# Second batch's matrix formed between the first y tiles, the first batch's by blocks, and slot arithmetic regrouped

## The edit

On TensorE the first batch's matrix is formed block by block (`m_first(i)`: one bank finished before the next), so that VectorE and ScalarE can scale and split block 0 while block 1 is formed. Of the second batch's matrix only the part k = 0 comes ahead of the y tiles; the parts k = 1, 2, 3 follow tiles 0, 1 and 2. The rows of the first three tiles get buffers of their own (`rows0`, `hx0`, `u0`). The shared weights' low halves are made in four pieces behind tiles 0 to 3, no longer in six behind tiles 5 to 15. In the slot stage the arithmetic is cut in other pieces, and the part that gives the experts' numbers follows `slots()`. In the expert loop VectorE multiplies the gate factors later.

```diff
-            m_matmul(0, (0,))
+            m_first(0)
             weighted_sums(NT - 1)
-            m_matmul(0, (1,))
+            m_first(1)
             misc("a1")
-            m_matmul(0, (2, 3))
+            m_first(2)
+            m_first(3)
             pe.wait_ge(misc_read, len(MISC))
             h_matmul()
-            m_matmul(1)
+            m_second(0)
...
             for t in range(NT):
                 y_matmul(t)
+                if t < DC - 1:
+                    m_second(t + 1)
...
+            def m_first(i):
+
+                for k in range(DC):
+                    pe.wait_ge(swq_lo, k + 1)
+                    last = m_part(0, i, k)
+                    if i == DC - 1:
+                        last.then_inc(mk_mm, 1)
+                if i < DC - 1:
                     last.then_inc(mk_mm, 1)
+
+            def m_second(k):
+
+                pe.wait_ge(swq_lo, DC + k + 1)
+                for i in range(DC):
+                    if k == 0 and i >= 2:
+                        pe.wait_ge(m32_ready, i - 1)
+                    last = m_part(1, i, k)
+                last.then_inc(mk_mm, 1)
...
             dve.wait_ge(ga_in, 16)
-            dve.wait_ge(swq_lo, B * DC)
-            for i in range(DC):
-                m_block(0, i)
-            for i in range(DC):
-                m_block_lo(0, i)
+            for b in range(B):
+                link(dve.tensor_tensor(bc_g[:, b, :], bc_c[:, b, :], bc_ga[:, b, :], ALU.mult))
+            dve.scalar_tensor_tensor(nm1[:, :], mv1[:, :, 0], -1.0, rs[:, 0, :], ALU.mult, ALU.mult)
+            dve.reciprocal(std1[:, :], rs[:, 0, :]).then_inc(st_ready, 1)
+            dve.wait_ge(st_ready, 1)
+            m_block(0, 0)
+            y_factors()
+            m_block_lo(0, 0)
+            m_block(0, 1)
+            read_misc("a1")
+            m_block_lo(0, 1)
+            m_block(0, 2)
+            scaled_q_lo(1, 0)
+            m_block_lo(0, 2)
+            for k in range(1, DC):
+                scaled_q_lo(1, k)
+            m_block(0, 3)
+            m_block_lo(0, 3)
             dve.wait_ge(bout_in, 16)
             y_bias()
...
+                if t < DC:
+                    shared_in_lo(t)
                 if t in Y_CHUNKS:
                     s_mul_of(0, Y_CHUNKS[t])
-                if t in SHARED_LO:
-                    shared_in_lo(SHARED_LO[t])
...
                     if g == 1 and m < NS - 1:
-                        (slot_counts, slot_entries, slot_ranks)[m - 2]()
+                        if m == 2:
+                            slot_counts()
+                            expert_order()
+                        elif m == 3:
+                            slot_entries()
+                            row_ranks()
+                        else:
+                            row_entries()
...
                 if g == 1:
                     slots()
+                    entry_experts()
...
+            def gathered(of, to):
+
+                link(dve.tensor_tensor(upto[:, 1:3, :, :], oh[:, :, :, :], of, ALU.mult))
+                link(dve.tensor_reduce(to[:, :, :, 0], upto[:, 1:3, :, :], AX.X, ALU.add))
...
-                        for place in GB_AT[c]:
-                            select_gb(u, par, last, place)
+                        if c in (DC - 2, DC):
+                            select_gb(u, par, last, c // 2 - 1)
                     r_lo_of(u, par, last, 2 * NR - 1)
-                    for place in GB_AT[-1]:
-                        select_gb(u, par, last, place)
-                    if ahead:
-                        turn_columns(u + 1, 1 - par)
                     for place in range(tiles_of(par, last)):
                         expert_rows(u, par, last, place)
+                        if place == 1 and ahead:
+                            turn_columns(u + 1, 1 - par)
+                        select_gb(u, par, last, place + 2)
```

## What the kernel has to compute

```python
mod = (silu(c) @ wmod).reshape(2, 6, 1, -1)        # sa, ca, ga, sb, cb, gb
h = layernorm(x) * (1 + ca) + sa
Q, K, V = split((layernorm(h) * gamma + beta) @ W_in + b_in)
A = 0.5 * sum(cos_sim(rotary(K)) * cos_sim(rotary(V)), tokens) + 0.5
x = x + ga * ((A * Q) @ W_out + b_out + h)
h = layernorm(x) * (1 + cb) + sb
scores = softmax(h @ gate_w); w, e = top_k(scores, 2)
routed = sum over k of w[k] * (silu(h @ w_gate[e]) * (h @ w_up[e])) @ w_down[e]
shared = (silu(h @ sw_gate) * (h @ sw_up)) @ sw_down
out = x + gb * (routed + shared)
```

## The kernel as it stood

| | |
|---|---|
| median of 3 runs | 694.96 us (693.85 to 696.95) |
| profiled execution | 692.15 us, its span 690.4 us |
| TensorE busy | 650.5 us, 94% of the span |
| VectorE busy | 495.0 us, 72% |
| ScalarE busy | 269.3 us, 39% |
| chain that ended last | TensorE 60%, VectorE 20% |

### Profiler output for the unedited kernel

One profiled execution on the slowest core, in us unless ns is written; L12 is line 12 of the kernel. 1 busy time (PEld: TensorE's weight loads), 2 busy tenths in 40 slices (PEclk: granted clock), 3 DMA queues, 4 the chain that ended last, 5 costly groups with the idle time before them and its releaser, 6 DMA issues.

```text
span 690.4 us, 10579 instructions
## 1 busy us (share of the span) xinstructions
PE 650.5 (94%) x3666; PEld 534.1 (77%) x3666; DVE 495.0 (72%) x1099; ACT 269.3 (39%) x525; POOL 166.4 (24%) x211
## 2 busy tenths in 40 slices
PE   7699999999997799999699999999999999999995
PEld 3477677777765687788588788889889899898894
DVE  4887789835798878556876765459678696786953
ACT  3554354535432332322101301426447364564531
POOL 1223233310021111100000002203555435563133
PEclk9999999999998999999899999999999999999998
DMA  8912121104253522413023035336667666686144
GB/s 332 394 29 100 49 76 35 42 4 165 74 171 107 205 102 83 152 47 107 1 77 130 1 96 156 92 132 204 106 168 197 103 199 108 170 182 116 45 62 61
DMA packets 41151, 80.80 MB, mean 117 GB/s; under 512 B 5019, under 2 KB 13229, under 8 KB 40566
## 3 DMA queue, kind: packets, MB, share of 16 engines
q1 hardware_dynamic: 33382, 62.06, 27.0%
q0 software_dynamic: 7728, 18.22, 14.3%
HBM read 58.88 MB, written 22.56 MB: 118 GB/s over the span
## 4 chain that ended last, share of the span: by engine, by line
PE 60%; DVE 20%; issue 8%; ACT 5%; DMA 3%; SPq 1%; POOL 1%; POOLq 0%; ACTq 0%; DVEq 0%
PE bank L1755 17%; PE bank L1757 16%; PE bank L1756 16%; PE bank L2052 3%; DVE gtR L1664 1%; DVE gsel L1632 1%; PE bank L1885 1%; DVE st L1104 1%; DVE rows L1318 1%; PE bank L1821 1%; PE bank L1803 1%; DVE ht L1620 1%; DVE hx L1330 1%; ACT ht L963 1%; DMA sgraw<-in_L_ffn_sw_up 1%
## 5 line engine op out<-in xcount | busy, mean ns | idle before, releaser
L1755 PE MATMUL bank<-xt,sgu 128*128 128x512 f32 x176 | 71.4, 406 | 10.1 <-DVE sgu L1088 9.7
L1755 PE MATMUL bank<-ht,ew 128*128 128x256 f32 (+1 forms) x256 | 74.2, 290 | 0.0
L667 POOL DMA_INDIRECT out_rows<-y,si x35 | 54.8, 1565 | 77.3 <-DVE y L1684 69.5
L1756 PE MATMUL bank<-ht,ew 128*128 128x256 f32 (+1 forms) x256 | 73.1, 285 | 0.0
L1757 PE MATMUL bank<-ht,ew 128*128 128x256 f32 (+1 forms) x256 | 73.0, 285 | 0.0
L1757 PE MATMUL bank<-xt,sgu 128*128 128x512 f32 x176 | 70.3, 400 | 0.0
L1756 PE MATMUL bank<-xt,sgu 128*128 128x512 f32 x176 | 70.3, 399 | 0.0
L1755 PE MATMUL bank<-wkv,xt 128*128 128x512 f32 x128 | 53.9, 421 | 2.2 <-DVE xt L1133 2.2
L1756 PE MATMUL bank<-wkv,xt 128*128 128x512 f32 x128 | 50.5, 394 | 0.0
L1757 PE MATMUL bank<-wkv,xt 128*128 128x512 f32 x128 | 50.4, 394 | 0.0
L647 POOL COPY gi<-gidx 128x5 int32 (+1 forms) x8 | 7.7, 963 | 174.0 <-DVEq L1593 134.2
(11 more groups left out here) (373 smaller groups left out, 1639.2 us busy)
## 6 DMA issues: line engine op xcount, KB each, us to landing
xring<-in_L_attn_X SPq DMA_DIRECT2D x32, 256.0 KB, 2.8
ewst<-in_L_ffn_w_gate SPq DMA_DIRECT2D x8, 704.0 KB, 5.1
ewst<-in_L_ffn_w_up SPq DMA_DIRECT2D x8, 704.0 KB, 4.9
slots<-in_L_wmod SPq DMA_DIRECT2D x4, 1024.0 KB, 7.2
x_d<-rows SPq DMA_DIRECT2D x16, 256.0 KB, 2.0
h_d<-hx SPq DMA_DIRECT2D x16, 256.0 KB, 2.0
xrow<-x_d SPq DMA_DIRECT2D x16, 256.0 KB, 2.8
out_rows<-xrow SPq DMA_DIRECT2D x16, 256.0 KB, 2.0
```

The costliest lines, as they stand in the source:

```text
L667: pool.indirect_dma_start(out=out, out_offset=bass.IndirectOffsetOnAxis(ap=si[0:CR[j], par, j:j + 1], axis=0), in_=y[0:CR[j], j, :], in_of ...
L1755: nc.tensor.matmul(dst, a[0], b[0], start=first, stop=False)
L1756: nc.tensor.matmul(dst, a[0], b[1], start=False, stop=False)
```

## Expected

The prediction took TensorE and VectorE to bound the kernel by turns, with VectorE setting the pace from tile 4 on. From 694.96 us it took 9 us (second rows) and 7 us (slots), giving 679.0 us, between 672 and 688.

## On the chip

Run time went down by 3.1%.

The changed kernel takes 673.61 us (median of 4 runs, 672.86 to 675.56) against 695.24 us before: a ratio of 0.9692, 95% interval 0.9662 to 0.9722, 21.6 us less. Timed again beside the last experiment it took 672.38 us.

The account below looks back on a forecast made before the run.

Parts of the forecast that it names:

- second-row stage: Second rows: of 9.7 us waits for shared low halves and 4 us of half clock, 9 us are gained.
- slot stage: Slot arithmetic: the 6.1 us wait falls to about 1 us and the clock holds, 5 + 2 = 7 us gained.
- expert loop: Expert loop: the later multiplying of gate factors counts as nothing.
- The first tile: Second rows: 36 matmuls, 8.2 us, move behind y tiles 0 to 2, so this tile can begin near 170 us.
- the small work ahead of the first tile: Before the second rows: VectorE has some 16 us of it in 12 us, with the bias row last.
- The wait for the bias row: Ahead of the first tile: a new TensorE wait of 2 to 3 us.
- The late low half: Slot stage: it landed at 343.98 us and should land near 339 us.
- the clock: Slot stage: the clock holds after the shortened wait, counted as 2 us of the 7 us.
- The way to slower: Ahead of the first tile: bias row held over 5 us, clock falls, expert loads wait, 699 us; chance of slower 0.03.

Follow-up runs that it names:

- the last experiment: Changed kernel with second matrix whole ahead of the first y tile and shared low halves in six pieces behind tiles 5 to 15: 681.30 us.

## Afterwards

### Why the prediction came out right, and which of its terms did not

The forecast was 679.0 us (672 to 688): 9 us from the second-row stage, 7 us from the slot stage, nothing from the expert loop. Measured were 673.61 us, 21.6 us less than the 695.24 us before. The main cause is that TensorE waits less for VectorE: VectorE now does first what TensorE waits for and puts off what can wait, and part of TensorE's own work, 36 matmuls of the second matrix, runs where TensorE would wait. TensorE's two costliest waits, 9.7 us in all for low halves of the shared weights and 6.1 us behind the slot arithmetic, went to nothing and to 0.5 us, and seven short ones in the expert loop disappeared. By stages (second rows, slots, expert loop) the profiles give 10.9, 4.8 and 4.6 us, 20.3 us of the 21.6 us between the medians. The two stages that were counted on gave 15.7 us where 16 were forecast; that agreement is luck, as one term was 1.9 us too small and the other 2.2 us too large.

- **Second rows: 9 us forecast, 10.9 measured; right in mechanism.** Matmuls were to move under VectorE's rows, and low halves into the same gaps. The first tile began 17.39 us after the first product of the first matrix, against 25.62 before: 8.2 us sooner, as forecast. With the second matrix put back whole ahead of the tiles the stage grew by 4.6 us; with the low halves put back behind tiles 5 to 15 it grew by 6.5 us and the wait for them was 7.9 us; with both put back by 7.7 us. So each is needed, and they are not to be added. The remaining 3.2 us the forecast did not have: it took the small work ahead of the first tile for a cost alone. With both moves undone VectorE still began its first rows 2.2 us sooner than before, with a wait of that length for ScalarE gone.
- **The wait for the bias row: 2 to 3 us forecast, 1.1 measured.** TensorE was to wait for this row, the last of VectorE's small work ahead of the first tile. The wait exists and is smaller.
- **Slot stage: 7 us forecast, 4.8 measured.** The late low half landed 44.1 us after the first product with the shared down weights before the change (343.98 - 299.89), and 38.5 us after it now (331.23 - 292.75): 5.6 us earlier, where about 5 were forecast, and the wait fell to 0.5 us. What was missed is that TensorE, released 5.6 us earlier, met the next VectorE results sooner, and the slot marks (`hot_col`) came only 4.4 us earlier: its waits for them went from 1.0 to 2.0 us, those for the shared rows (`xrow`) from 0.7 to 1.4 us. Of the 4.8 us that leaves about 1 us for the clock, where 2 were counted (an estimate by difference: 4.8 - 5.5 + 1.0 + 0.7). With the old pieces put back the 6.1 us wait returned with clock 0.50 behind it, and the kernel took 679.59 us.
- **Expert loop: nothing forecast, 4.6 measured. This is the step that failed.** The view of waits before the change had it: TensorE waited seven times, 2.9 us in all, for the rows of an expert's tiles. These rows stood in VectorE's queue behind factors that only later tiles need, and the forecast put their later place at nothing without giving a reason. With only the factors put back, and with them a 0.16 us copy that had moved too, the loop took 232.99 us against 227.00, the waits came back at 4.3 us, and the kernel took 679.87 us.
- **The way to slower** asked for a wait of over 5 us ahead of the first tile and a fall of the clock there; the wait was 1.1 us, the clock was 1.00 there, and nothing of it happened.

The waits of TensorE before the change on which the last two stages rest (rows of experts, slot marks, shared rows; total us, times, longest us):

```profile
PE bank L1755 <- DVE y L1684: 2.9, 7, 0.6
...
PE bank L1988 <- DVE hot_col L1407: 1.0, 2, 0.5
PE bank L1755 <- DVE xrow L1441: 0.7, 1, 0.7
```

VectorE's timeline at the end of the first expert shows the order plainly: before the change a factor of 0.74 us ends, a copy follows, and the row starts at 483.27 us; after it the row starts directly behind the last low half, at 470.78 us, and the factor comes next. The Trainium skill, page "PSUM — Partial Sum Buffer", section "Engine vs sequencer instructions", says that VectorE's queue is strictly first in, first out. By that rule what stands ahead of an urgent instruction delays it even when its own result is not yet wanted. The trace agrees: with the factors put back ahead of the rows VectorE was busy 170.2 us in the loop, against 171.1 us with them behind, and yet the seven waits were back. There it is the place in the queue that counts, and not the amount of work; in the slot stage, where pairs of operations also became one, the two were not told apart.

### What to carry to other kernels

For each wait of the engine that bounds the kernel, look at what stands directly ahead of the releasing instruction in the other engine's queue, and ask of each piece when its result is needed; move what can wait behind the release, and fill that engine's known waits with it. Short waits that recur in a loop belong in the sum: seven waits of 0.33 to 0.57 us were worth 4.6 us. Two moves that fill the same gap are tried singly and together before their gains are added.

### What the runs showed that was not expected

The short waits of the expert loop cost more than their length. The loop lost 4.6 us with waits of 2.9 us gone. The third expert of the kernel before shows it in TensorE's timeline:

```profile
540.56 0.40 PE L1757 MATMUL bank<-ew,gtR 96*128 96x512 f32 x1
541.41 0.50 PE L1755 MATMUL bank<-ew,gtR 128*128 128x512 f32 x1 [0.46 <-DVE y L1684]
541.75 0.39 PE L1756 MATMUL bank<-ew,gtR 128*128 128x512 f32 x1
```

The wait is 0.46 us, but the product behind it began 0.85 us after the one ahead of it, and the next one 0.34 us later, where products without a wait follow at 0.23 us: 0.73 us more in all. From the first product of this expert's down weights to that of the next it is 28.15 us (564.75 - 536.60), and 27.46 us after the change (550.94 - 523.48). What the time beyond the wait consists of is open.

A lower clock cost nothing that shows where VectorE set the pace. The changed kernel, timed again, had these stretches with a granted clock of 0.85 and 0.73, where its first profile shows 1.00 throughout:

```profile
208.00:212.00 4.00, 2.46 (x8) 2.04 (x9) 3.90 (x8) 1.36 (x3) 0.99 (x1) 0.85 0.48 149
212.00:216.00 4.00, 4.00 (x14) 3.17 (x14) 3.93 (x9) 1.37 (x3) 0.99 (x1) 0.73 0.59 177
```

VectorE is busy throughout both. The stage took 136.12 us, and that of the first profile 136.21 us, so no cost of the lower clock shows, within the 0.9 us by which this stage differs between profiles.

The first second rows now wait for a transfer. The chain of work of the changed kernel (start, duration):

```profile
175.80 0.69 DVE junk L1313
176.50 0.02 issue
176.51 4.91 DMA bc_s<-mod_d
181.43 0.03 DVEq L1333
181.46 0.04 issue
181.50 0.76 DVE rows L1336
```

The shift row `bc_s` is loaded only after the bias row has been summed and takes 4.91 us; VectorE waits 2.9 us for it before the first tile's rows, against 0.8 us before the change. That an earlier load would gain this was not tried.
